# Attention output kept turned up to the output product, with the reciprocal row sums turned in its place

**Profile.** One profiled execution on the slowest core, in us unless ns is written; L12 is line 12 of the kernel. 1 busy time (PEld: TensorE's weight loads), 2 busy tenths in 40 slices (PEclk: granted clock), 3 DMA queues, 4 the chain that ended last, 5 costly groups with the idle time before them and its releaser, 6 DMA issues. The chain is left out here.

```text
span 2925.9 us, 67422 instructions
## 1 busy us (share of the span) xinstructions
PE 2712.4 (93%) x22514; PEld 2216.9 (76%) x22514; DVE 1687.0 (58%) x4625; ACT 1412.2 (48%) x2637; POOL 786.8 (27%) x817
## 2 busy tenths in 40 slices
PE   5999499999999999999999999999699899899898
PEld 4888377777777787777777777777678888788787
DVE  6888376566576567567567567667341531532522
ACT  2000256666666656666666666566243243243342
POOL 3666513423422432431440441341300000000000
PEclk9999799999999999999999999999899899899899
DMA  4776412112112202202202211211344444445344
GB/s 145 231 226 199 156 38 82 66 39 81 66 39 81 77 28 81 78 28 88 71 29 85 71 59 57 81 65 39 139 152 147 161 144 152 151 144 192 114 146 153
DMA packets 147990, 305.90 MB, mean 105 GB/s; under 512 B 20660, under 2 KB 63412, under 8 KB 141112
## 3 DMA queue, kind: packets, MB, share of 16 engines
q1 hardware_dynamic: 129592, 267.09, 26.5%
q10 hardware_dynamic: 18048, 34.25, 3.8%
HBM read 201.64 MB, written 99.61 MB: 103 GB/s over the span
## 5 line engine op out<-in xcount | busy, mean ns | idle before, releaser
L642 ACT ACTIVATE rows<-rows,row_min 128x256 f32<-128x256 f32 (+14 forms) x480 | 600.1, 1254 | 24.9 <-issue 17.7
L650 ACT ACTIVATE pt<-ps_t 128x512 f32<-128x512 f32 (+3 forms) x800 | 401.8, 536 | 408.7 <-PE ps_t L796 406.9
L796 PE MATMUL ps_t<-ident,rows 128*128 128x128 f32 x4320 | 575.9, 281 | 3.8
L816 PE MATMUL ps_v<-pt,v 128*64 128x128 f32 x8704 | 564.8, 278 | 8.8 <-DVE pt L712 8.6
L816 PEld LDWEIGHTS ps_v<-pt,v 128*64 128x64 f32 x8704 | 470.4, 137 | 115.5 <-issue 79.7
L796 PEld LDWEIGHTS ps_t<-ident,rows 128*128 128x128 f32 x4320 | 468.3, 141 | 89.7 <-issue 70.8
L698 DVE CUSTOM_DVE_ANT_0 rows<-ps_s,bias,row_min 128x512 f32<-128x512 f32 (+3 forms) x768 | 463.4, 648 | 72.4 <-PE ps_s L774 72.4
L712 DVE COPY pt<-ps_t 128x512 f32<-128x512 f32 (+2 forms) x480 | 280.2, 600 | 288.0 <-PE ps_t L796 282.4
L698 DVE CUSTOM_DVE_ANT_0 rows<-ps_s,bias 128x512 f32<-128x512 f32 (+2 forms) x482 | 300.2, 661 | 188.9 <-PE ps_s L774 188.8
L774 PE MATMUL ps_s<-k_hi,q_hi 64*128 64x512 f32 (+2 forms) x1284 | 283.1, 437 | 83.4 <-POOL k_lo L602 56.3
L774 PEld LDWEIGHTS ps_s<-k_hi,q_hi 64*128 64x128 f32 x1284 | 123.7, 188 | 156.0 <-issue 87.5
(11 more groups left out here) (111 smaller groups left out, 4080.5 us busy)
## 6 DMA issues: line engine op xcount, KB each, us to landing
slab_hi<-slab_scratch SPq DMA_DIRECT2D x100, 512.0 KB, 3.7
slab_lo<-slab_scratch SPq DMA_DIRECT2D x100, 512.0 KB, 4.5
qk_scratch<-turned_qk SPq DMA_DIRECT2D x272, 64.0 KB, 2.3
qk_scratch<-turned_qk ACTq DMA_DIRECT2D x272, 64.0 KB, 2.4
q_raw<-qk_scratch SPq DMA_DIRECT2D x17, 1024.0 KB, 5.5
k_raw<-qk_scratch SPq DMA_DIRECT2D x17, 1024.0 KB, 8.2
v<-v_scratch SPq DMA_DIRECT2D x17, 1024.0 KB, 10.3
v_scratch<-v_rows SPq DMA_DIRECT2D x16, 1024.0 KB, 4.6
```

The lines of the kernel that those rows point to most:

```text
L642: act.activation(r, r, ACT.Exp, bias=row_min[:, t, head, last:last + 1], scale=-1.0, accum_out=row_sum[:, t, head:head + 1]).then_inc(expe ...
L650: act.activation(pt[:, t % 2, head, k0:k0 + k, :], ps_t[:, bank(e), 0:k * P].rearrange("p (k c) -> p k c", k=k), ACT.Copy).then_inc(out_by ...
L796: last = pe.transpose(ps_t[:, bank(e), j * P:(j + 1) * P], rows_of(t)[:, head, (k0 + j) * P:(k0 + j + 1) * P], ident[:])
L816: last = pe.matmul(ps_v[d, t % 2, :], v[:, u, k, d], pt[:, t % 2, head, k, :], start=k == 0, stop=k == t)
```

**Starting point.**

| what | us |
|---|---|
| time, median of 3 (lowest to highest) | 2933.3 (2928.6 to 2934.7) |
| the profiled execution's own time | 2928.93 |
| its span | 2925.9 |
| TensorE busy | 2712.4 (93%) |
| VectorE busy | 1687.0 (58%) |
| ScalarE busy | 1412.2 (48%) |
| GpSimd busy | 786.8 (27%) |

**Task.**

```
q, k, v = split(x @ w_qkv + b_qkv);  q, k = rope(q), rope(k)
weights = softmax(q k^T / sqrt(192) + alibi, causal)
attn    = weights @ v                                  # per head, 2048 x 64
y       = layernorm(x + attn @ w_out + b_out)          # 1024 -> 256
h       = silu(y @ w1 * s1) * (y @ w2 * s2)            # 256 -> 1024
h       = gelu(h @ h1 * sh1);  h = gelu(h @ h2 * sh2)  # 1024 -> 1024, twice
out     = layernorm(y + h @ w3 * s3)                   # 1024 -> 256
```

**Patch.** In attention, VectorE writes the reciprocal of each row sum 64 times over, as a 128x128 tile per query tile, and TensorE turns that tile where it turned the output before. ScalarE still empties `ps_v` into `o_sb`; VectorE multiplies `o_sb` by the turned reciprocals and the result is stored as (head channel, query). In feed-forward no turning of attention's output is left: ScalarE and VectorE split the loaded rows directly, for the next chunk already at the end of the present one, in place of `hb_hi` and `hb_lo`. The rows of x come into a tile of their own ahead of the chunk, the output product waits for the sums' bank to have been read tile pair by tile pair, and the up products run six column blocks of the first half of the tokens ahead of the second half, with the second half's y turned after four of them.

```diff
-        o_nat = sb("o_nat", [P, 4, 2 * DH])
+        o_turned = sb("o_turned", [P, 4, P])
+        inv_rows = sb("inv_rows", [P, 2, 2, DH])
...
-        row_inv = sb("row_inv", [P, NT, 2])
...
-                            dst = attn_dram[b * NT + t, :, bass.ds(g * 4 + u * 2, 2), :]
-                            sp.dma_start(dst, o_nat[:, t % 4, :].rearrange("p (h d) -> p h d", h=2)) \
+
+                            half, tile = divmod(t % TT, TT // 2)
+                            cols = bass.ds((2 * g + u) * BANK + tile * P, P)
+                            sp.dma_start(attn_dram[b * (NT // TT) + t // TT, half, :, cols], o_turned[:, t % 4, :]) \
                                 .then_inc(stored[t % 4], 16)
...
             def copy_o(n, t):
                 act.wait_ge(pv_done, n * NT + t + 1)
+
+                wait_evacuated(act, *((n, (t - 2, 2, 0)) if t >= 2 else (n - 1, (NT - 2 + t, 2, 0))))
                 act.activation(o_sb[:, t % 2, :], ps_v[:, t % 2, :], ACT.Copy).then_inc(o_copied, 1)
...
             def invert(n, t):
+
                 dve.wait_ge(exped, n * 2 * NT + 2 * t + 2)
-                dve.reciprocal(row_inv[:, t, :], row_sum[:, t, :]).then_inc(inverted, 1)
+                dve.reciprocal(inv_rows[:, t % 2, :, :],
+                               row_sum[:, t, :].rearrange("p (h a) -> p h a", a=1).to_broadcast([P, 2, DH])) \
+                    .then_inc(inverted, 1)
 
             def norm(n, t):
                 e = (t, 2, 0)
-                dve.wait_ge(inverted, n * NT + t + 1)
+                dve.wait_ge(o_copied, n * NT + t + 1)
                 dve.wait_ge(stored[t % 4], n * (NT // 4 * 16) + (t // 4 + 1) * 16)
                 dve.wait_ge(turned, n * N_ENTRIES + PLACE[e] + 1)
-                dve.tensor_tensor(o_nat[:, t % 4, :].rearrange("p (h d) -> p h d", h=2),
-                                  ps_t[:, bank(e), 0:P].rearrange("p (h d) -> p h d", h=2),
-                                  row_inv[:, t, :].rearrange("p (h a) -> p h a", a=1).to_broadcast([P, 2, DH]),
-                                  ALU.mult).then_inc(out_by_dve, 1)
+                dve.tensor_tensor(o_turned[:, t % 4, :], ps_t[:, bank(e), 0:P], o_sb[:, t % 2, :], ALU.mult) \
+                    .then_inc(out_by_dve, 1)
...
+                    if t:
+
+                        pe.wait_ge(o_copied, n * NT + t)
...
-            def turn_o(n, t):
+            def turn_inverse(n, t):
+
                 e = (t, 2, 0)
                 ring_wait(n, e)
-                pe.wait_ge(o_copied, n * NT + t + 1)
-                pe.transpose(ps_t[:, bank(e), 0:P], o_sb[:, t % 2, :], ident[:]).then_inc(turned, 1)
+                pe.wait_ge(inverted, n * NT + t + 1)
+                pe.transpose(ps_t[:, bank(e), 0:P], inv_rows[:, t % 2, :, :].rearrange("p h d -> p (h d)"), ident[:]) \
+                    .then_inc(turned, 1)
...
-                            turn_o(n, t - 1)
+                            turn_inverse(n, t - 1)
...
 
+OPENING = 6
+TURN_AT = 4
+UP_ORDER = [(m, h) for h in range(HALVES) for m in range(OPENING)] + \
+    [(m, h) for h in range(HALVES) for m in range(OPENING, MT)]
...
+        x_next = sb("x_next", [P, TT, DM])
...
-        attn = hb_lo[:].bitcast(F32)
-        at_hi, at_lo = hb_hi, ha_lo
+
+        at_hi, at_lo = (x[:].rearrange("p k t -> p (k t)").rearrange("p (h k t) -> p h k t", h=HALVES, k=MT)
+                        for x in (hb_hi, hb_lo))
+        attn = hb_lo[:].rearrange("p k t -> p (k t)").bitcast(F32)
+        QUARTER = MT // 2 * BANK
+        PIECE_K = MT // 4
...
-            return m // 2 * 4 + half * 2 + m % 2 + 1
+            return UP_ORDER.index((m, half)) + 1
...
-        def load_attn(queue, c):
-            for i in range(TT // 2):
-                queue.dma_start(attn[:, 2 * i:2 * i + 2, :], attn_rows[c, i]).then_inc(attn_loaded[i], 16)
+        def load_attn(queue, c, half):
+            for i in (2 * half, 2 * half + 1):
+                queue.dma_start(attn[:, i * QUARTER:(i + 1) * QUARTER],
+                                attn_dram[c, half, :, i % 2 * QUARTER:(i % 2 + 1) * QUARTER]) \
+                    .then_inc(attn_loaded[i], 16)
...
+        def attn_tile(x, k, t):
+            return x[:, t // HT, k, t % HT * P:(t % HT + 1) * P]
...
+            def load_x(c):
+                for g in range(2):
+                    sp.dma_start(x_next[:, g * HT:(g + 1) * HT, :], x_rows[c, g]).then_inc(x_loaded[g], 16)
+
+            for half in range(HALVES):
+                load_attn(sp, 0, half)
+                load_slab(half)
+            load_x(0)
+            for s in range(2, SLOTS):
                 load_slab(s)
-                if s == 1:
-                    load_attn(sp, 0)
-            with sp.Fori(0, CHUNKS) as c:
-                for g in range(2):
-                    sp.dma_start(y_nat[:, g * HT:(g + 1) * HT, :], x_rows[c, g]).then_inc(x_loaded[g], 16)
+            def chunk_loads(c, last):
                 for s in range(SLABS):
                     wait_used(sp, c, s)
                     hold(sp, sp_passed)
+                    if s == SLAB_HID and not last:
+                        sp.wait_ge(x_added, c * TT + 2 * TT)
+                        hold(sp, sp_passed)
+                        load_x(c + 1)
+                    if s == SLAB_DOWN - 1 and not last:
+
+                        load_attn(sp, c + 1, 0)
                     load_slab(s + SLOTS)
+                    if s == SLAB_DOWN - 1 and not last:
+                        load_attn(sp, c + 1, 1)
...
-                for g in range(2):
-                    sp.wait_ge(out_stored[g], c * 16 + 16)
-                hold(sp, sp_passed)
+
+            with sp.Fori(0, CHUNKS - 1) as c:
...
+            pool.sem_inc(x_added, TT)
+            pool.sem_inc(acc_read, TT)
+            for g in range(2):
+                pool.sem_inc(out_stored[g], 16)
...
-                    pool.tensor_tensor(y_nat[:, t, :], y_nat[:, t, :], b_out[:], ALU.add).then_inc(x_biased, 1)
+                    pool.tensor_tensor(x_next[:, t, :], x_next[:, t, :], b_out[:], ALU.add).then_inc(x_biased, 1)
...
+            def attn_high(c, half):
+                for j in range(4):
+                    if j % 2 == 0:
+                        act.wait_ge(attn_loaded[2 * half + j // 2], c * 16 + 16)
+                    ks = slice(j * PIECE_K, (j + 1) * PIECE_K)
+                    act.activation(at_hi[:, half, ks, :], at_lo[:, half, ks, :].bitcast(F32), ACT.Copy) \
+                        .then_inc(attn_hi_ready, 1)
+
+            for half in range(HALVES):
+                attn_high(0, half)
             with act.Fori(0, CHUNKS) as c:
...
-                for u in range(2 * TT):
-                    t, k0 = u // 2, u % 2 * 4
-                    act.wait_ge(attn_turned, c * 2 * TT + u + 1)
-                    act.activation(at_hi[:, k0:k0 + 4, tile_cols(t)],
-                                   ps_m[:, u % 4, :].rearrange("p (k c) -> p k c", k=4), ACT.Copy) \
-                        .then_inc(attn_hi_ready, 1)
...
-                with act.If(c < CHUNKS - 1):
-                    load_attn(act, c + 1)
                 act.preload_act_table(ACT.Sqrt)
-                sqrt(1, 0)
-                sqrt(1, 1)
+                for half in range(HALVES):
+                    with act.If(c < CHUNKS - 1):
+                        attn_high(c + 1, half)
+                    sqrt(1, half)
...
+            def attn_low(c, half):
+                for j in range(4):
+                    dve.wait_ge(attn_hi_ready, c * 8 + half * 4 + j + 1)
+                    ks = slice(j * PIECE_K, (j + 1) * PIECE_K)
+                    dve.tensor_tensor(at_lo[:, half, ks, :], at_lo[:, half, ks, :].bitcast(F32),
+                                      at_hi[:, half, ks, :].bitcast(F32), ALU.subtract).then_inc(attn_lo_ready, 1)
+
+            for half in range(HALVES):
+                attn_low(0, half)
             with dve.Fori(0, CHUNKS) as c:
...
-                def attn_low(t):
-                    for u in (2 * t, 2 * t + 1):
-                        k0 = u % 2 * 4
-                        dve.wait_ge(attn_hi_ready, c * 2 * TT + u + 1)
-                        dve.tensor_tensor(at_lo[:, k0:k0 + 4, tile_cols(t)],
-                                          ps_m[:, u % 4, :].rearrange("p (k c) -> p k c", k=4),
-                                          at_hi[:, k0:k0 + 4, tile_cols(t)].bitcast(F32), ALU.subtract) \
-                            .then_inc(attn_lo_ready, 1)
...
                 def add_x(pair):
 
                     tiles = (2 * pair, 2 * pair + 1)
                     dve.wait_ge(acc_done, c * 2 * TT + tiles[1] + 1)
+                    for t in tiles:
+                        dve.wait_ge(x_biased, c * TT + t + 1)
+                        if t % HT == 0:
+
+                            dve.wait_ge(out_stored[t // HT], c * 16 + 16)
+                        hold(dve, dve_passed)
```

(136 more changed lines are left out.)

6 lines of the change are left out of this document (1 added, 5 removed).

**Effect.** Run time went down by 2.3%.

The kernel after takes 2862.9 us (median of 4 runs, 2861.2 to 2867.9) against 2931.0 us before on the same chip (4 runs, 2926.8 to 2934.7): ratio 0.9771, 95% interval 0.9751 to 0.9791, so 68 us less. The profiled execution of after took 2867.9 us, the longest of its four, and has a span of 2865.8 us, 60.1 us less than that of before; the traces therefore account for 60 of the 68 us.

What follows compares the result with a forecast made beforehand. TensorE was taken as the limit in feed-forward and nearly always busy in attention, VectorE following with short rests. Saving 45 us at boundaries plus 2 in the first chunk, minus 16 in attention, gives 2933 to 2902 us, range 2872 to 2940.

Steps and rivals of the forecast that it cites:

- the saving at the chunk boundaries: Feed-forward, between chunks: removed transposes and waits leave TensorE's path, saving 15 us at each of three boundaries, 45 us.
- y wait: Feed-forward, chunk boundary: TensorE's wait for y, 3.2 us, counted among the 21 us there.
- the loop's turn: Feed-forward, chunk boundary: "issue" idle of TensorE where the loop turns, 4 us, untouched by the change.
- the first chunk gains next to nothing: Feed-forward, first chunk: removed work is paid back by 6 MB needed before its first product; about 2 us saved.
- the cost to attention: Attention: larger reciprocals add some 307 us to VectorE, mostly absorbed; TensorE loses 16 us in all.
- TensorE loses about 1 us per head pair: Attention: the part of VectorE's added work not absorbed by its rests, 16 x 1 = 16 us.
- The prediction's rival: Attention: VectorE sets the pace, 0.6 us in 12 tiles of 16 pairs, 115 us, giving 3001 us; chance of slower 0.14.
- as many as before: Attention: the count of transposes was taken as unchanged; no size was given.

**Why the prediction was right on feed-forward and wrong on attention.**

**Main cause.** The kernel became 68 us faster (60 in the traces), and by far the most of it comes from feed-forward, 864.4 to 815.6 us: the 256 transposes and the waits on their emptying left the path of TensorE, which sets that stage's time. Put back alone, transposes whose results nothing read made the stage 26.7 us longer. Attention, 1732.4 to 1722.0 us, added a gain of 10 where a loss of 16 was forecast. Of the 37 us between forecast (31 less) and measurement (68 less), 26 are attention's, 3 are small terms, and 8 are the difference between the profiled executions and the medians.

**Right: the saving at the chunk boundaries.** The prediction took 15 us for each of three, from 12.4 us between the last down product and the first output product, five groups of transposes at 1.03 us and a y wait of 3.2 us, less 4 us for the loop's turn and 2 us of other waits, which stay. The distance from chunk to chunk fell by 15.8, 15.5 and 15.5 us. The loop's turn stayed (4.2 to 4.7 us). The saved terms measure 8.1 us for the stretch between the two products, 4.2 for five groups (0.83 us each, as when put back) and 1.6 of the y wait (1.6 us stay as another wait at the up products): 13.9 us, where the prediction's own add up to 14.6 before rounding. What its sum did not contain is the clock: at a boundary TensorE is at half clock (the lower of its two levels, granted clock 0.5) for 17 us before and 7 after, and the last 1.7 us of the 15.6 go with that. So the close agreement is in part luck. Over the whole stage, 27 of the 49 us are the transposes' own time and 8 are idle time of TensorE; the other 14 are busy time, which goes with the time at half clock, 85.2 us before and 60.7 after.

**Right: the first chunk gains next to nothing.** The prediction had 2 us, since the transposes and the y wait saved there are paid back by data needed before the first product. The first chunk gained 1.5 us: the first product waits 23.2 us for a weight slab, where the first transpose waited 15.0 us for attention's rows.

**Wrong: the cost to attention.** The step that failed was "TensorE loses about 1 us per head pair", 16 us in all: attention became 10.4 us shorter. The step had two faults.

The first is the size of the reciprocals' cost. The prediction drew a line through 156 ns for 128x2 and 175 ns for 128x4 to 1.35 us for 128x128. One takes 0.944 us, and 256 of them add 202 us to VectorE, not 307. All of it fits into the time in which VectorE waited for TensorE's scores and turned weights: ahead of the first, full-width eviction of a tile its rests fell from 97 to 7 us, and ahead of the full-width copies of the turned weights from 230 to 189. With the reciprocals made small again VectorE was busy for 171 us less, and attention took 1721.2 us, as long as with the big ones (1722.0). So no price shows in the traces; up to some 6 us could hide behind 11 us more at half clock in the run with the small ones, but not 16. The room was nearly used up, though: with each reciprocal made twice, attention took 28.9 us longer, and TensorE's waits for the row minima, which VectorE writes as it empties the scores, went from 9 to 72. The prediction's rival, that VectorE paces attention and adds 115 us, did not come about.

The second is a gain left out. Before, the transposition in attention needed ScalarE's copy of the output; now it needs only the reciprocal sums, which are there earlier. The prediction counted transposes ("as many as before") and not what they wait for. The last transposition of every second head pair stands right ahead of the loop's jump, and there TensorE idled 3.69 us on the mean of seven jumps before and 2.86 after; the stretches at half clock around the seven jumps add up to 41.0 us before and 27.3 after. With the wait for the copy put back into the changed kernel, the idle time was 3.78 us, the half clock 44.4 us, and attention took 12 us longer. With attention's half of the change alone the kernel took 12 us less than before (ratio 0.9959, 0.9944 to 0.9974), so the gain is attention's own.

What that adds up to: of attention's 10.4 us, 4.3 are idle time of TensorE (85.0 us before, 80.6 after; seven jumps times 0.83 are 5.8 less, and 1.5 more stand elsewhere). The other 6.1 us are busy time (1647.5 to 1641.4 us) for the same 17164 products, and they go with 21 us less at half clock in attention (78.0 to 56.9), 14 of them around the jumps.

By what way the wait lengthens the jump can be read from the transfers: the next product starts 1.6 to 1.9 us after a 16 KB packet of instructions has landed, at all 56 jumps of the eight kernels traced. In the three kernels that wait for the copy this packet starts 0.6 to 1.4 us after TensorE's last transposition has ended, in the five that don't 0.1 to 0.7 us before. So with the wait the code behind the jump is asked for later. The transposition itself is hardly late: the copy holds it up by 2.3 us in all, in eight places. That TensorE asks for the code only once its instructions ahead of the jump no longer wait is the reading that fits these times; no run tried it by itself.

**What stays open.** The two halves of the change made alone give 12 and 42 us, together 54 of the 68. Feed-forward's half alone had three loop turns of 10.2, 10.6 and 8.9 us, where the whole change has 4.2 to 4.7 at the same place: 16.5 us, enough for the gap of 14. In each of the long turns two 16 KB packets of instructions come one after the other, in the short ones one. Why the loop needs the second there is not known. Nor is it known why the kernel with small reciprocals, with a trace like that of the whole change, was some 13 us slower in the timed runs.

**What to carry to other kernels.**

Price a removed transpose with the waits on its emptying and the half clock that goes with them: in the feed-forward stage, where TensorE sets the time, the transposes' own time was a little over half of the gain (27 of 49 us). Work added to an engine that follows another is paid from its rests first: add up its idle time ahead of the instructions behind the new one, and forecast a loss only for what goes beyond. When an instruction's input changes, look at what the old input was waited for, above all where a loop's jump stands behind it: a wait there also put off the fetch of the code behind the jump.

**What the runs showed of the hardware.**

**A reciprocal over more elements costs less per element.** 128x2 took 156 ns, 128x4 175 ns and 128x128 944 ns on VectorE: an estimate of (944 - 175) / 124 = 6.2 ns for each further element of a partition, where the first two sizes give 9.5. A product of two 128x128 tiles took 234 ns. The Trainium skill, page "VectorE: DVE Perf Modes", section "Walkthrough: the 8-slice pipeline in each mode", says that the reciprocal is an iterative divide in hardware with a repeat count of 8; the trace agrees that it is dearer than a plain pass, by a factor of 4 for the whole instruction.

**A loop's jump costs TensorE microseconds, and the same jump not always the same.** In attention it idled 2.45 to 4.10 us, in feed-forward 4.2 to 4.7 us in the kernel after and 8.9 to 10.6 us with attention's code as before. The end of the gap follows a 16 KB packet of instructions on queue q8: in attention the next product starts 1.6 to 1.9 us after it has landed, and the long gaps in feed-forward have two such packets where the short ones have one. (q8 is taken for TensorE's: in both stages it carried one packet per 210 to 240 of TensorE's recorded instructions.) The releaser that the rows name there differs for like gaps (GpSimd's `k_lo`, or "issue"), so the name does not tell the cause. The Trainium skill, page "Runtime: NRT & Kernel Launch", section "Instruction fetch mechanics", says that a taken branch to code outside the fetched window waits for a transfer of that code; the packet at every jump agrees with it. No run here changed the code's place alone, so what decides on the number of packets is not shown.
